# The k projection placed behind level 16 in TensorE's queue

### Which function is being tuned?

```python
q = relu(einsum('bsd,ed->bse', x, Wq) + bq)
k = relu(einsum('bsd,ed->bse', x, Wk) + bk)
v = einsum('bsd,ed->bse', x, Wv) + bv
a = sigmoid(einsum('bsd,ed->bse', x, Wa) + ba)
def step(carry, inp):                      # over the tokens
    s, z = carry
    q_t, k_t, v_t, a_t = inp
    s = a_t[:, :, None] * s + k_t[:, :, None] * v_t[:, None, :]
    z = a_t * z + k_t
    return (s, z), einsum('bi,bij->bj', q_t, s) / (sum(q_t * z) + EPS)
```

### What was edited?

On TensorE, level 16 of unit v_ is issued ahead of the k projection of unit w instead of behind it. The waits in front of each piece move with it. No instruction is added or taken away, and the queues of the other engines stay as they are.

```diff
                     mm.then_inc(s["logits"], 1)
+                level(4, 16)
                 if live(w):
                     need(pe, "q_ready", w + 1)
                     projection(1, 1, "k_mm")
-                level(4, 16)
                 if live(w):
                     need(pe, "a_ready", w + 1)
                     for m in range(NT):
```

### What did one profiled run look like?

One profiled execution on the slowest core, in us unless ns is written; L12 is line 12 of the kernel. 1 busy time (PEld: TensorE's weight loads), 2 busy tenths in 40 slices (PEclk: granted clock), 3 DMA queues, 4 the chain that ended last, 5 costly groups with the idle time before them and its releaser, 6 DMA issues.

```text
span 642.8 us, 13827 instructions
## 1 busy us (share of the span) xinstructions
PE 468.4 (73%) x5100; PEld 294.6 (46%) x5100; DVE 396.4 (62%) x1522; ACT 304.0 (47%) x656; POOL 167.1 (26%) x239
## 2 busy tenths in 40 slices
PE   4799999999997436888888888888877666555200
PEld 2344444444442124566666666665655535445200
DVE  4753554554544413699998889999998633744420
ACT  0123323323223136688888778888886562211000
POOL 2000000000000000003333333333333352777773
PEclk9899999999997557899998889999999656955555
DMA  4051121121200000001111111111000017211000
GB/s 157 16 187 42 41 82 42 47 76 42 69 13 0 2 25 10 14 7 42 41 42 35 35 35 35 35 36 34 25 24 23 21 33 230 95 39 34 23 18 1
DMA packets 26435, 29.06 MB, mean 45 GB/s; under 512 B 5255, under 2 KB 20853, under 8 KB 26112
## 3 DMA queue, kind: packets, MB, share of 16 engines
q1 hardware_dynamic: 21584, 23.32, 11.9%
q0 software_dynamic: 4352, 4.47, 2.5%
q10 hardware_dynamic: 432, 0.38, 0.2%
HBM read 15.01 MB, written 17.69 MB: 51 GB/s over the span
## 4 chain that ended last, share of the span: by engine, by line
PE 47%; DVE 17%; ACT 13%; POOL 12%; issue 8%; DMA 2%; SPq 0%; DVEq 0%; POOLq 0%; ACTq 0%
POOL out L404 10%; PE pair L440 9%; PE pair L520 3%; ACT L784 3%; ACT L779 3%; PE pair L529 3%; PE pair L601 3%; PE pair L454 3%; DVE state L991 3%; PE pair L511 2%; PE pair L464 2%; PE pair L557 2%; PE pair L458 2%; PE pair L468 2%; PE pair L480 2%
## 5 line engine op out<-in xcount | busy, mean ns | idle before, releaser
L440 PE MATMUL pair<-xin,wconv 128*128 128x470 f32 x256 | 114.2, 571 | 8.6 <-DMA ssm_out<-in_ssm_out 8.6
L440 PEld LDWEIGHTS pair<-xin,wconv 128*128 128x128 f32 x256 | 49.8, 195 | 63.1 <-issue 54.6
L391 POOL DMA_INDIRECT slots<-pay,slot x64 | 68.9, 1076 | 23.0 <-issue 14.6
L372 POOL TENSOR_SCALAR pay<-cst 128x4 int32<-128x4 f32 x16 | 4.6, 290 | 270.0 <-DVE pay L1143 269.1
L404 POOL DMA_INDIRECT out<-res,u x56 | 54.6, 976 | 28.9 <-issue 16.8
L520 PEld LDWEIGHTS pair<-qs,k 128*32 128x32 f32 x2560 | 30.9, 114 | 59.9 <-DVE near L1085 48.4
L520 PE MATMUL pair<-qs,k 128*32 128x32 f32 x2560 | 40.3, 201 | 23.5 <-DVE near L1085 23.4
L557 PE MATMUL pair<-u,wqkav 128*128 128x470 f32 x96 | 49.5, 601 | 3.2 <-ACT q L790 3.2
L978 DVE TENSOR_TENSOR u<-pair,rstd 128x470 f32<-128x470 f32 x16 | 10.4, 648 | 60.3 <-ACT rstd L728 60.3
L683 PE MATMUL pair<-wexp_c,ut 128*128 128x128 f32 x128 | 24.6, 353 | 26.9 <-DVE res L1236 26.2
L376 POOL TENSOR_SCALAR r_over<-r_rank 128x4 f32<-128x4 f32 x16 | 7.8, 488 | 137.0 <-DVE r_rank L1130 137.0
(11 more groups left out here) (228 smaller groups left out, 1115.3 us busy)
## 6 DMA issues: line engine op xcount, KB each, us to landing
slots<-empty SPq DMA_DIRECT2D x12, 393.0 KB, 3.6
xin<-in_x SPq DMA_DIRECT2D x15, 249.0 KB, 2.9
u<-slots SPq DMA_DIRECT2D x14, 262.0 KB, 4.1
wsel<-in_we SPq DMA_DIRECT2D x32, 64.0 KB, 2.7
out<-plain SPq DMA_DIRECT2D x16, 128.0 KB
out<-plain SPq DMA_DIRECT2D x16, 107.0 KB
wexp<-in_wexp SPq DMA_DIRECT2D x1, 1024.0 KB, 5.0
bexp<-in_bexp SPq DMA_DIRECT2D x1, 1024.0 KB, 7.1
```

The source lines that it names most:

```text
L391: pool.indirect_dma_start(out=slots, out_offset=bass.IndirectOffsetOnAxis(ap=slot[zp][:, m:m + 1], axis=0), in_=pay[zp][:, m, :], in_offse ...
L440: mm = pe.matmul(psH[par][:, 0:W], wconv[:, j, :], xin[par][:, :, 2 * j:2 * j + L], start=(j == 0), stop=(j == TAPS - 1))
```

### What were the times without the change?

| | |
|---|---|
| median of the runs | 639.82 us |
| the profiled execution | 644.57 us, span 642.8 us |
| TensorE matmul busy | 468.4 us (73%) |
| VectorE busy | 396.4 us (62%) |
| ScalarE busy | 304.0 us (47%) |
| GpSimd busy | 167.1 us (26%) |
| chain that ended last | TensorE 47%, VectorE 17%, ScalarE 13%, GpSimd 12%, issue 8% |
| one full pass of stage 2 | about 16.0 us |

### Faster or slower?

The kernel now needs 1.2% more time.

The change made the kernel slower: 648.49 us median (four runs, 647.25 to 649.74) against 640.48 us (four runs, 639.6 to 641.34), a ratio of 1.012 with a 95% interval of 1.010 to 1.0141. The forecast was 639.6 us, no difference. The profiled execution of the kernel before, 644.57 us, is none of the four. With the experiments the kernel before ran 19 times more: 16 executions took 639.24 to 642.94 us, two 645.09 and 647.87 us, and one, of 1475.47 us, is a slow one and stands in no ratio here.

A forecast was written before the change was run, and what follows sets the result against it. Stage 2 was taken as bound by a chain of waits between TensorE and VectorE. A gain of 0.5 us, taken back by passes without idle, summed to about zero: 639.6 us, range 637.0 to 642.0.

The forecast's parts named there:

- The moved wait: TensorE ahead of level 16: waits for VectorE's level 8 until 410.66 at least, idle about 0.2 us with the hand-over.
- The way to slower that the prediction priced: Hand-over of 0.15 us starts level 16 0.31 us late; 2.1 us in all, 641.9 us; slower by over 0.3%: 0.21.
- The gain: Ahead of level 32 on TensorE: at most 0.22 us idle per pass, 2.2 us ceiling; expected perhaps 0.05 us each.
- ten passes with idle ahead of level 32 and four without: Stage 2 on TensorE: ten gain perhaps 0.05 us each, 0.5 us; the others lose up to 0.2 us each.

### Why was the prediction wrong?

**The main cause.** The change is slower because TensorE's clock falls to 1.2 GHz in 8 of the 12 full passes of stage 2 (a pass is one round of its software pipeline, about 16 us), where an execution of the kernel before at 639.94 us has no such fall. Each costs 1.50 us: 12.0 us. Against that the new order gains 0.23 us in each of the 12 passes, 2.8 us. The 12 passes took 192.33 us in that execution of before and 201.58 us after the change, 9.25 us more; the two passes ahead of them were 1.07 us shorter, and the whole execution shows 8.5 us (648.47 less 639.94). With two matmuls of no use per pass in TensorE's idle time ahead of levels 4 and 8 (the steps of the scan with blocks of 4 and 8 tokens), the changed kernel had no fall and took 635.83 us.

**The moved wait** was named rightly: level 16 now waits for VectorE's level 8 and starts 5.70 us into the pass, where the k projection started at 5.48. That 0.2 us was forecast. The way to slower that the prediction priced, a hand-over of 0.15 us at this wait and 641.9 us, is not what came: the hand-over measured 0.05 us.

**The gain was mis-sized.** The prediction took TensorE's work between logits and level 32 as 2.51 us in either order, so that the new wait of 0.2 us would eat the 0.22 us of idle ahead of level 32. It is 2.27 us after the change (410.03 to 412.30): from the start of the k projection to the next piece 0.89 us in place of 0.96, and from the start of the v projection 0.99 in place of 1.16. The 1.16 ran to the modelled end of the last piece; now the next piece starts 0.99 us into a v projection of 1.05. So a sum of recorded durations in one order was no constant of the work. Why the v projection itself went from 1.16 to 1.05 us is not shown. A pass at the full clock came to 15.80 us in place of 16.03, where no gain was forecast.

**The step that failed** is one that the prediction didn't write down: that a pass keeps the clock that it had, so that a change in the number of falls was put at nothing. It counted ten passes with idle ahead of level 32 and four without, and carried that division over to the changed kernel as one of waits, with a loss of up to 0.2 us for each of the four. But the four are the passes with a fall: in each of them VectorE waits 0.9 us for level 32, and in the others TensorE waits 0.2 us for VectorE. Waits of the kernel before, 246 to 486 us:

```profile
DVE prod L1073 <- PE pair L529: 3.6, 4, 0.9
```

The table of before gave the clock of those passes too, 0.89 in three slices of 16 us. Three of the four are full passes and lasted 17.0 us against 16.0: a fall cost 1.0 us, four times what the order could gain. The range, 637.0 to 642.0 us, had no room for a change in their number; the profiled execution of before, 644.57 us with its falls, lies outside it.

**Why the falls came** is shown as far as this. With the change they begin 5.7 to 6.8 us after the start of a pass, as windows of the granted clock show; without it, in the three of the profile of before, at 6.5 to 6.6 us. Ahead of that place TensorE waits, in either order, 0.89, 0.67 and 0.71 us for VectorE and runs many short matmuls of 16 and 32 columns. The change takes the next wide piece, the k projection of 470 columns, from 5.48 to 6.09 us, behind one more level of 32-column matmuls. Dense work put into the idle of that stretch ended the falls (8 to 0). The same work in the dense part of the pass left 4, in one execution. With one more matmul in the changed kernel's dense part three of the four passes without a fall took 15.92 to 15.96 us, and 8 passes had one; with the kernel before cut to 15.96 us, by leaving out half of a block of its attention matrix, 1 had. So the length of a pass doesn't account for them. And the falls became dearer, 1.5 us in place of 1.0. That goes with the k projection, which now lies in the slow stretch as well: 1.41 us in the pass from 420.13 us, against 1.05 at the full clock. The pass in which the fall began last, at 6.8 us, cost the least, 1.2 us.

What stays open is why the clock fell in one pass and not in its neighbour. Over the first 6.60 us of a pass the changed kernel's TensorE was busy 5.01 us where the clock then fell and 5.02 us where it didn't; windows of both passes:

```profile
420.13:426.73 6.60, 5.01 (x114) 3.00 (x113) 6.16 (x34) 6.48 (x14) 4.73 (x6) 1.00 0.28 73
404.33:410.93 6.60, 5.02 (x114) 3.01 (x113) 6.15 (x34) 6.47 (x14) 4.72 (x6) 1.00 0.30 74
```

The same stretch of the kernel before, and of the changed one with the two matmuls in the idle:

```profile
405.02:411.62 6.60, 5.09 (x100) 2.74 (x102) 6.15 (x34) 6.47 (x14) 4.72 (x6) 1.00 0.29 77
413.33:419.93 6.60, 5.88 (x118) 3.77 (x117) 6.15 (x34) 6.47 (x14) 4.71 (x6) 1.00 0.30 77
```

The two orders differ by 0.08 us of recorded work there, so what in the new order brings the falls, the later k projection or the level ahead of it, is argued and not shown. Nor is a rhythm beside the work ruled out: the falls of the changed kernel began 17.1 us apart (four times), 34.1 us (twice) and 47.8 us (once), and no run tested it.

The Trainium skill ("TensorE: Matmul & The Clock Gate", "A second HAM failure mode: psum-queue depth-cycling") tells of a kernel in which frequent short idles between groups of matmuls made the clock go back and forth between its two levels. The trace agrees as far as that the clock falls with no wait of TensorE longer than 0.89 us, and that filling most of two of the idles ended it.

### What carries over to other kernels?

Before moving a wide matmul in TensorE's queue, look at the granted clock of single passes, not only at the stage's mean: where some passes already show a fall, the order of sparse and dense work is a term of the sum, here 1.5 us per fall against 0.23 us per pass. Where TensorE waits for another engine ahead of such a place, a matmul of no use in that idle time can be worth more than a better order: here 12.7 us on the changed kernel. On the kernel before it was worth 2.0 us, and order and filling together 5.0 us (640.85 to 635.83). And read more than one execution of the kernel before, since its profiled one may hold falls that one near its median hasn't.

### What did the runs show of the hardware that was not expected?

The granted clock takes two values, 0.50 and 1.00, and windows between are mixtures of them: by windows of 0.1 us the pass from 420.13 us has 1.00 at 426.5 us, 0.97 from 426.7 and 0.50 from 426.8. A fall to 0.50 lasted about 3.4 us in that pass (426.8 to 430.2 us) and came while TensorE was busy for three quarters of the pass so far (5.01 of 6.60 us).

The extra work that kept the clock up cost no time of its own: 0.87 us more TensorE work per pass left it at 15.80 us, and 0.86 us more left the pass of the kernel before at 16.03 us.
